# Output projection token by token from the last attention pair on, and half of the second FFN's norm and router moved into its rounds

## The chip, the cores and the metric

The kernel runs on one NeuronCore of a Trainium2 chip. The metric is the device time of one execution in microseconds; before the change it was measured three times. A trace of one further execution shows what each engine did. Names: PE is TensorE (matmul), PEld its weight loads, DVE is VectorE, ACT is ScalarE, POOL is GpSimd, SP issues DMAs.

## The reference, cut to what matters

A "macaron" block on x of 4 batches x 512 tokens x 128 features: half an FFN, attention, half an FFN, each on a layer norm of x.

```
x = x + 0.5 * ffn(layernorm(x))
x = x + attn(layernorm(x))          # 16 heads of 64, softmax, then @ Wo (1024 x 128)
x = x + 0.5 * ffn(layernorm(x))
# ffn: logits = x @ router (8 experts); top 2 of the softmax give the weights of
#   sum over e of w[e] * (silu(x @ w1[e]) @ w2[e]), plus a shared expert
#   sigmoid(x @ gate) * ((silu(x @ g) * (x @ u)) @ down)
```

All is fp32. The attention's quotient is a running one (each block of 64 keys divides by the running sum), and the kernel turns this into one more term of the exponent.

## The kernel before, in words

Each engine has its own instruction stream, written out by hand and run in order; semaphores join them. Nothing is planned at build time, so the order in the code is the order on the engine.

**Phase 0, the first FFN.** For each batch of 512 tokens (4 tiles of 128): DVE makes the norm (`stats_of`, `scales`, `normed`), PE turns the tokens to features by tokens (`turn_x`), ACT copies the result as the high part (`turned`, L412) and DVE takes the low part (`lo`, L691). `logits` is a product of three single-pass matmuls (`three`), its result is copied by ACT, turned back by PE (`turn_logits`, L1071), and `router` on DVE picks the two experts of each token in 13 small dependent steps, with one exponential on ACT (`router_exps`). A round then runs over nine experts of one batch: `hidden` (three matmuls of 512 columns into one of psA's four banks), `silu` on ACT, `second` (L1097: four fp32 matmuls of 128x128, two records each in the trace), and `add` on DVE (L790: four additions into x). `second` runs one expert behind `hidden` (FFN_LAG 1). The tenth `hidden` of a round is the shared expert's other half, which `gate` on DVE multiplies in. `hidden` of a new batch waits for the last `silu` of the batch before.

**Attention.** 64 units (batch times head), two in a `pair_of_units`. For unit u and key tile k the PE makes `scoresT` (L1150) and `add_c` (L1159) into psB[k % 2], ACT takes the exponential (`weighted`, L466) into pT, and the products with v (`first_products`, `last_products`, L1115) sum into psY; ACT copies psY into oT (`output`, L443), features by tokens. The last call of `pair_of_units`, turn 15 and s = 2, has only this tail to do. Of its order, before:

```
scoresT(0, 0)   scoresT(0, 1)   add_c(0, 0)   add_c(0, 1)   last_products()
scoresT(0, 2)   scoresT(0, 3)   add_c(0, 2)   add_c(0, 3)
scoresT(1, 0)   scoresT(1, 1)   add_c(1, 0)   add_c(1, 1)
scoresT(1, 2)   scoresT(1, 3)   add_c(1, 2)   add_c(1, 3)   first_products()
```

**After attention.** For each batch the PE sums eight matmuls of 512 columns with wo as weights (L1314) into a bank of psA, ACT copies it (L604), the PE turns it back in four transposes (`turn_back`, L1306), and DVE adds it to x (L1028) and makes the norm: `stats_of` (L643), `scales` (L658 to L680) and `normed` (L701). `turn_x` of two batches before is put between. When all four batches have their logits, `router(1)` starts for all 16 tiles and finishes batch 0's; the others' steps lie between batch 0's additions.

**Phase 1, the second FFN**, runs four rounds as phase 0 does. `HEAD_START` (4) `hidden` products of batch 0 are made ahead. The results go out by one DMA a batch.

Of the kernel before, what the change touches and what calls it, by code (L numbers as in the profile page):

```python
# [5 lines left out]
def macaron_kernel(nc, x_in, wq_in, wk_in, wv_in, wo_in, router_in, w1_in, w2_in, gate_up_in,  # L6
# [23 lines left out]
    ALU = mybir.AluOpType  # L30
# [26 lines left out]
    with ctx:  # L57
# [100 lines left out]
        zT_ps = sem("zT_ps"); zT_s = sem("zT_s"); z_ps = sem("z_ps"); z_s = sem("z_s")  # L158
# [45 lines left out]
        def wait_normed(eng, norm, b):  # L204

            if norm == 1:
                eng.wait_ge(xn_act_s, B - 2 + b + 1)
            elif norm == 0 and b >= 2:
                eng.wait_ge(xn_act_s, b - 1)
            else:  # L210
                eng.wait_ge(xn_s, b + 1 if norm == 0 else 2 + b + 1)

        def turn_bank(norm, b):
            return psM[:, :] if norm == 1 else psA[:, b, :]
# [182 lines left out]
        def _(act):  # L397
# [27 lines left out]
            def logits(phase, b):  # L425
                act.wait_ge(logit_ps, B * phase + b + 1)
                nc.scalar.activation(logitT[b], (psM, psY)[b % 2][0:NE, :], ACT.Copy).then_inc(logitT_s, 1)

            def router_exps(phase):
                act.wait_ge(rexp_in, phase + 1)  # L430
                lv = rt[:, 1, :].rearrange("p (t e) -> p t e", e=16)
                nc.scalar.activation(lv[:, :, 0:NE], lv[:, :, 0:NE], ACT.Exp).then_inc(rexp_s, 1)
# [133 lines left out]
            router_exps(0)  # L566
# [41 lines left out]
            for b in range(B):  # L608
                if b in (0, B - 1):
                    turned(2, B - 2 + b // (B - 1))  # L610
                logits(1, b)
            router_exps(1)
            for e in range(NE):
                silu(1, 0, e)
            with act.Fori(1, B) as b:
                for e in range(NE):
                    silu(1, b, e)
# [3 lines left out]
        def _(dve):  # L621
# [89 lines left out]
            def router_start(phase):  # L711

                logit, ls, m, sel1, sel2 = rt_rows
                dve.wait_ge(lt_ps, phase + 1)
                step(V.tensor_copy(logit[:, :, 0:NE],
                                   psM[:, 0:TILES * 16].rearrange("p (t e) -> p t e", e=16)[:, :, 0:NE]))
                step(V.tensor_reduce(m[:, :, 8:9], logit[:, :, 0:E], AX.X, ALU.max))
                V.tensor_scalar(ls[:, :, E:NE], logit[:, :, E:NE], -1.0, None, ALU.mult)
                V.tensor_tensor(ls[:, :, 0:E], logit[:, :, 0:E], over_e(m[:, :, 8:9], TILES), ALU.subtract)\
                 .then_inc(rexp_in, 1)  # L720
                last[0] = post(V.tensor_tensor(comb[:, :, 0:E], logit[:, :, 0:E],
                                               over_e(m[:, :, 8:9], TILES), ALU.subtract))

            def router_step(k, phase, first, end):
# [25 lines left out]
                elif k == 9:  # L750
                    dve.wait_ge(rexp_s, phase + 1)
# [12 lines left out]
            def router(phase):  # L764

                router_start(phase)
                started = last[0]
                for k in range(13):
                    router_step(k, phase, 0, 1)
                need(last[0])  # L770
                last[0] = started
# [25 lines left out]
            def first_experts(phase):  # L797
                def others_router(k):
                    if k < 13:
                        router_step(k, phase, 1, B)  # L800

                for e in range(NE):
                    if e == NE - FFN_LAG - 1:
                        gate(phase, 0)
                    add(phase, 0, e, others_router)
                need(last[0])
# [164 lines left out]
            router(0)  # L971
            first_experts(0)
# [52 lines left out]
            for b in range(B):  # L1025
                dve.wait_ge(z_ps, b + 1)
                xb = x[:, b * (QT * D):(b + 1) * (QT * D)]
                V.tensor_tensor(xb, xb, psB[b % 2][:, :], ALU.add).then_inc(z_s, 1)  # L1028

                stats_of(2, b, z_s, b + 1)  # L1030
                if b >= 1:
                    lo(2, b - 1)
                scales(2, b, b + 1)
                normed(2, b, 5 + b)
            lo(2, B - 1)
            router(1)
            first_experts(1)
            with dve.Fori(1, B) as b:
# [7 lines left out]
        def _(pe):  # L1046
# [14 lines left out]
            def logits(phase, b):  # L1061
                pe.wait_ge(xT_lo_s, 2 * B * phase + b + 1)
                if b >= 2:
                    pe.wait_ge(logitT_s, B * phase + b - 1)
                three((psM, psY)[b % 2][:, :], router_hi[:, :], router_lo[:, :],
                      xT_hi[:, b * S:(b + 1) * S], xT_lo[:, b * S:(b + 1) * S]).then_inc(logit_ps, 1)

            def turn_logits(phase):
                pe.wait_ge(logitT_s, B * (phase + 1))
                for t in range(TILES):  # L1070
# [49 lines left out]
            def pair_of_units(i, s, only=None):  # L1120
# [98 lines left out]

                scores(2, 0)  # L1220
# [42 lines left out]
            turn_logits(0)  # L1263
# [37 lines left out]
            def turn_back(b):  # L1301
                pe.wait_ge(zT_s, b + 1)
                if b >= 2:
                    pe.wait_ge(z_s, b - 1)
                for t in range(QT):
                    ins = T.transpose(psB[b % 2][:, t * P:(t + 1) * P], pT[:, b, t * P:(t + 1) * P],  # L1306
                                      ident[:, :])
                ins.then_inc(z_ps, 1)


            for b in range(B):
                pe.wait_ge(o_s, PAIRS * (b + 1))
                for h in range(PAIRS):
                    ins = T.matmul(psA[:, b, :], wo[:, h * D:(h + 1) * D],  # L1314
                                   oT[:, (b * PAIRS + h) * S:(b * PAIRS + h + 1) * S],
                                   start=(h == 0), stop=(h == PAIRS - 1))

                    if h == 0 and b >= 2:
                        turn_x(2, b - 2)
                    if h == 1 and b >= 1:  # L1320
                        turn_back(b - 1)
                ins.then_inc(zT_ps, 1)
            turn_back(B - 1)
            turn_x(2, B - 2)
            for b in range(B):
                if b == B - 1:
                    for j in range(B - 1):
                        hidden(1, 0, j)
                    turn_x(2, B - 1)
                logits(1, b)  # L1330
            turn_logits(1)
            for j in range(B - 1, HEAD_START):
                hidden(1, 0, j)
            for e in range(NE):
                expert(1, 0, e, HEAD_START)
            with pe.Fori(1, B) as b:
# [30 lines left out]
```

## Time and profile before

| | |
|---|---|
| median of three executions | 687.57 us (687.44 to 688.56) |
| the profiled execution's own time | 685.37 us |
| its span, first to last instruction | 683.6 us |
| PE busy | 634.5 us (93%) |
| DVE busy | 529.3 us (77%) |
| ACT busy | 518.8 us (76%) |
| POOL busy | 181.2 us (27%) |
| mean granted TensorE clock | 0.978 of full |

The times are from the span's start. A matmul's duration in the trace is longer than the distance to the next one, since matmuls are pipelined; where a rate matters, read the distance between starts.

### The profile page before, as it was taken

How to read it: one execution, taken by the hardware profiler on the slowest of the kernel's cores; microseconds unless marked ns; L12 is line 12 of the kernel's file. 1: busy time of each engine (PE TensorE's matmuls, PEld its weight loads, DVE VectorE, ACT ScalarE, POOL GpSimd, SP SyncE). 2: the span in 40 equal slices, each digit the busy share in tenths (PEclk: the TensorE clock that was granted, in tenths of full speed). 3: DMA queues.
4: the chain of work that ended last, by engine and by line, in shares of the span. 5: the costliest groups of instructions: out<-in, count | busy, mean ns of one | idle time of the engine just before them, and what ended most of it. 6: DMA issues, size and time to landing. Idle time of an engine off the chain costs nothing.

```text
span 683.6 us, 12457 instructions
## 1 busy us (share of the span) xinstructions
PE 634.5 (93%) x2920; PEld 417.1 (61%) x2920; DVE 529.3 (77%) x1496; ACT 518.8 (76%) x1088; POOL 181.2 (27%) x158
## 2 busy tenths in 40 slices
PE   1899967699999999999999999999999989978997
PEld 0688855455656566565666566565665533447996
DVE  5598778488888888888888888888888860677776
ACT  3534356599999999999999999999999983124332
POOL 4130012133334332333324333243323420000000
PEclk9999997899999999999999999999999999998999
DMA  7122416365768657576575765857668510000001
GB/s 213 45 96 121 108 24 170 100 169 135 209 148 217 165 145 208 149 208 169 146 211 149 200 169 148 221 147 191 178 148 223 144 44 0 0 1 0 17 15 31
DMA packets 82502, 88.57 MB, mean 130 GB/s; under 512 B 8496, under 2 KB 53552, under 8 KB 82352
## 3 DMA queue, kind: packets, MB, share of 16 engines
q1 hardware_dynamic: 79824, 87.06, 47.9%
q10 hardware_dynamic: 2656, 1.25, 0.7%
q8 instruction: 9, 0.15, 0.1%
q14 instruction: 13, 0.11, 0.0%
HBM read 16.98 MB, written 4.19 MB: 31 GB/s over the span
## 4 chain that ended last, share of the span: by engine, by line
PE 75%; ACT 4%; DVE 3%; issue 1%; DMA 1%; SPq 0%; DVEq 0%; ACTq 0%
PE psY L1115 16%; PE psB L1150 10%; PE psA L1134 9%; PE psB L1159 9%; PE psA L1139 8%; PE psM L1050 3%; PE psM L1051 3%; PE psA L1314 3%; PE psM L1052 3%; PE psB L1097 3%; PE psY L1097 2%; PE psA L1052 1%; PE psA L1050 1%; PE psA L1051 1%; ACT pT L466 1%
## 5 line engine op out<-in xcount | busy, mean ns | idle before, releaser
L371 POOL TENSOR_TENSOR half<-e_sb 128x512 f32<-128x512 f32 x128 | 163.1, 1284 | 350.0 <-DVE dd L849 190.9
L829 DVE TENSOR_REDUCE bmax<-psA 128x16 f32<-128x1024 f32 x128 | 155.1, 1212 | 39.7 <-PE psA L1139 36.2
L455 ACT ACTIVATE e_sb<-psA,dd 128x512 f32<-128x512 f32 x256 | 162.5, 691 | 10.1 <-DVE dd L833 8.9
L466 ACT ACTIVATE pT<-psB 128x512 f32<-128x512 f32 x256 | 147.5, 608 | 5.7 <-PE psB L1159 4.9
L1115 PE MATMUL psY<-pT,v_st 128*64 128x512 f32 x512 | 125.4, 612 | 0.0
L1150 PE MATMUL psB<-q_hh,k_hl 128*128 128x512 f32 x256 | 100.1, 431 | 5.9 <-ACT pT L466 5.9
L438 ACT ACTIVATE e_sb<-psA 128x512 f32<-128x512 f32 x72 | 42.6, 597 | 70.9 <-PE psA L1052 69.2
L821 DVE TENSOR_REDUCE bsum<-half 128x16 f32<-128x512 f32 x128 | 84.6, 681 | 4.5 <-POOL half L371 4.2
L1134 PE MATMUL psA<-k_hl,q_hh 128*128 128x512 f32 x256 | 84.6, 412 | 3.4 <-ACT e_sb L455 2.0
L1159 PE MATMUL psB<-q_lc,k_hb 81*128 81x512 f32 x256 | 84.1, 410 | 0.8 <-ACT q_lc L516 0.8
L516 ACT ACTIVATE q_lc<-oT 17x128 fp32r<-17x128 f32 x256 | 78.7, 307 | 4.0 <-DVE oT L890 0.2
L1139 PE MATMUL psA<-k_hb,q_lc 65*128 65x512 f32 x256 | 81.3, 399 | 0.0
L1150 PEld LDWEIGHTS psB<-q_hh,k_hl 128*128 128x128 f32 x256 | 47.9, 189 | 54.4 <-ACT pT L466 25.6
L1115 PEld LDWEIGHTS psY<-pT,v_st 128*64 128x64 f32 x512 | 31.5, 137 | 61.5 <-issue 60.6
L1134 PEld LDWEIGHTS psA<-k_hl,q_hh 128*128 128x128 f32 x256 | 46.8, 193 | 36.2 <-ACT e_sb L455 22.7
L790 DVE SCALAR_TENSOR_TENSOR x<-psB,rt,x 128x128 f32<-128x128 f32 (+1 forms) x192 | 55.7, 343 | 11.7 <-PE psB L1097 10.1
L1159 PEld LDWEIGHTS psB<-q_lc,k_hb 81*128 81x128 f32 x256 | 46.4, 190 | 15.5 <-ACT q_lc L516 10.4
L1139 PEld LDWEIGHTS psA<-k_hb,q_lc 65*128 65x128 f32 x256 | 49.1, 192 | 11.0
L1097 PEld LDWEIGHTS psB<-w,e_sb 128*128 128x128 f32 x384 | 50.1, 193 | 4.8 <-DVE e_sb L779 1.1
L1097 PE MATMUL psB<-w,e_sb 128*128 128x128 f32 x384 | 51.1, 277 | 0.3 <-DVE e_sb L779 0.3
L1050 PE MATMUL psA<-xT_hi,w_hi 128*128 128x512 f32 (+1 forms) x80 | 37.0, 463 | 0.0
L790 DVE SCALAR_TENSOR_TENSOR x<-psY,rt,x 128x128 f32<-128x128 f32 (+1 forms) x96 | 28.4, 344 | 8.4 <-PE psY L1097 7.0
(135 smaller groups left out, 857.7 us busy)
## 6 DMA issues: line engine op xcount, KB each, us to landing
q_hh<-qk_pair SPq DMA_DIRECT2D x128, 128.0 KB, 2.4
k_hl<-qk_pair SPq DMA_DIRECT2D x128, 128.0 KB, 2.4
q_lc<-qk_pair SPq DMA_DIRECT2D x64, 128.0 KB, 2.4
k_hb<-qk_pair SPq DMA_DIRECT2D x64, 128.0 KB, 2.4
w<-w_split SPq DMA_DIRECT2D x32, 256.0 KB, 2.9
v_st<-v_next SPq DMA_DIRECT2D x32, 256.0 KB, 2.7
wv<-w_split SPq DMA_DIRECT2D x16, 256.0 KB, 3.0
xs_hi<-xT_hi SPq DMA_DIRECT2D x15, 256.0 KB, 2.7
```

The lines of the kernel that those rows point to most:

```text
L371: pool.tensor_tensor(half[:, g, :, :], ev[:, :, 0:BLK // 2], ev[:, :, BLK // 2:BLK], ALU.add).then_inc(half_s, 1)
L455: ins = nc.scalar.activation(e_sb[:, g, (q % 2) * S:(q % 2 + 1) * S], psA[:, q, :], ACT.Exp, bias=dd[:, k % 2, q, NBLK - 1:])
L466: nc.scalar.activation(pTs[u_k][:, k, :], psB[k % 2][:, :], ACT.Exp)\
L790: ins = V.scalar_tensor_tensor(xt, y_banks[e % 3][:, t * D:(t + 1) * D], weight, xt, ALU.mult, ALU.add)
L821: V.tensor_reduce(bsum[:, g * 2 * NBLK:(g + 1) * 2 * NBLK], half[:, g, :, :], AX.X, ALU.add).then_inc(bsum_s, 1)
L829: step(V.tensor_reduce(bmax_n[:, g * 2 * NBLK:(g + 1) * 2 * NBLK], psA[:, 2 * g:2 * g + 2, :].rearrange("p t (j k) -> p (t j) k", k=BLK), ...
L1097: ins = T.matmul(y_banks[e % 3][:, t * D:(t + 1) * D], src[:, t * P:(t + 1) * P], w2[:, e * D:(e + 1) * D], start=True, stop=True)
L1115: ins = T.matmul(psY[rows, :], v_st[which][:, k, rows], pTs[h][:, k, :], start=(k == 0), stop=(k == QT - 1))
L1134: T.matmul(psA[:, q, :], q_hh[tn][:, q * P:(q + 1) * P], k_hl[tn][:, :], start=True, stop=False)
L1139: ins = T.matmul(psA[:, q, :], q_lc[tn][0:C0, q * P:(q + 1) * P], k_hb[tn][0:C0, :], start=False, stop=True)
L1150: T.matmul(psB[k % 2][:, :], k_hl[tu][:, k * P:(k + 1) * P], q_hh[tu][:, :], start=True, stop=False)
L1159: T.matmul(psB[k % 2][:, :], k_hb[tu][:, k * P:(k + 1) * P], q_lc[tu][0:CR, :], start=False, stop=True).then_inc(sT_ps, 1)
```

## The change

It does two things.

1. The output projection has oT as weights and wo as the moving operand, so that its result is tokens by features and needs no transpose back and no copy: `out_projection(b, t)` sums eight 128x128 fp32 matmuls for each of 16 token tiles. Batch b's result goes to `z_banks[b]`. Tile 0 of batch 0 is put into attention's last pair, whose order is written out anew; the other 15 follow, with the turns of x and the logits of batches 0 and 1 between them. DVE adds a batch as soon as its bank is done (`attended`).
2. Before the second FFN only batches 0 and 1 are normed and routed. For batches 2 and 3 the scales lie between the additions of round 0, the norm's last step moves from DVE to ACT (`normed` after silu 5 and silu 7 of round 0), and turns, logits and router lie in rounds 0 and 1. Round 1 is written out instead of being the loop's first pass.

```
@@ banks
+        z_banks = (psM, psB[0], psY, psB[1])
+        def logit_bank(phase, b):
+            if phase == 0:
+                return (psM, psY)[b % 2][:, :]
+            return psA[:, 2 + b, :] if b < 2 else psM[:, :]
@@ ACT
-            for b in range(B):
-                if b >= 2:
-                    turned(2, b - 2)
-                act.wait_ge(zT_ps, b + 1)
-                nc.scalar.activation(pT[:, b, :], psA[:, b, :], ACT.Copy).then_inc(zT_s, 1)
+            for b in range(2):
+                turned(2, b)
+                logits(1, b)
-            router_exps(1)
+            router_exps(1, 0, 2)
             for e in range(NE):
                 silu(1, 0, e)
+                if e == 5:
+                    normed(2, 2, 7)
+                if e == 7:
+                    turned(2, 2)
+                    normed(2, 3, 7)
+            for e in range(NE):
+                silu(1, 1, e)
+                if e == 0:
+                    turned(2, 3)
+                if e in (2, 3):
+                    logits(1, e)
+                if e == 5:
+                    router_exps(2, 2, B)
@@ DVE
+            attended(0)
+            scales(2, 0, 1)
+            normed(2, 0, 5)
+            attended(1)
+            scales(2, 1, 2)
+            lo(2, 0)
+            normed(2, 1, 6)
+            attended(2)
+            lo(2, 1)
+            router(1, 0, 2, 2)
+            attended(3)
...
+            for e in range(NE):
+                if e == NE - FFN_LAG - 1:
+                    lo(2, 2)
+                    gate(1, 0)
+                add(1, 0, e, scales_2_3)
+            lo(2, 3)
...
+            for e in range(NE):
+                if e == 4:
+                    router_start(2, 2, B)
+                if e == NE - FFN_LAG - 1:
+                    gate(1, 1)
+                add(1, 1, e, router_2_3)
@@ PE
+            def out_projection(b, t):
+                if t == 0:
+                    pe.wait_ge(o_s, UNITS // 2 if b >= 2 else PAIRS * (b + 1))
+                for h in range(PAIRS):
+                    at = (b * PAIRS + h) * S + t * P
+                    ins = T.matmul(z_banks[b][:, t * D:(t + 1) * D], oT[:, at:at + P],
+                                   wo[:, h * D:(h + 1) * D], start=(h == 0), stop=(h == PAIRS - 1))
+                if t == QT - 1:
+                    ins.then_inc(z_ps, 1)
@@ PE, the last pair
+                    scoresT(0, 0)
+                    pe.wait_ge(v_s, 2 * TURNS)
+                    out_projection(0, 0)
+                    scoresT(0, 1)
+                    add_c(0, 0)
+                    add_c(0, 1)
+                    scoresT(0, 2)
+                    add_c(0, 2)
+                    scoresT(0, 3)
+                    add_c(0, 3)
+                    last_products()
+                    scoresT(1, 0)
+                    scoresT(1, 1)
+                    add_c(1, 0)
+                    add_c(1, 1)
+                    scoresT(1, 2)
+                    add_c(1, 2)
+                    scoresT(1, 3)
+                    add_c(1, 3)
+                    first_products()
@@ PE, after the last products
+            for t in range(1, QT):
+                out_projection(0, t)
+            for t in range(QT):
+                out_projection(1, t)
+            turn_x(2, 0)
+            out_projection(2, 0)
+            out_projection(2, 1)
+            logits(1, 0)
+            out_projection(2, 2)
+            out_projection(2, 3)
+            turn_x(2, 1)
+            out_projection(3, 0)
+            out_projection(3, 1)
+            logits(1, 1)
+            out_projection(3, 2)
+            turn_logits(1, 0, 2)
+            out_projection(3, 3)
+            for j in range(HEAD_START):
+                hidden(1, 0, j)
+            pe.wait_ge(z_s, B)
+            for e in range(NE):
+                expert(1, 0, e, HEAD_START)
+                if e == 7:
+                    turn_x(2, 2)
+            for e in range(NE):
+                expert(1, 1, e)
+                if e == 0:
+                    pe.wait_ge(xT_lo_s, 2 * B + 3)
+                    turn_x(2, 3)
+                if e in (2, 3):
+                    logits(1, e)
+                if e == 4:
+                    turn_logits(1, 2, B)
```

## Rows read from the trace of the kernel before

**Rows 1.** Busy time by stretch (window, length, then engines), granted clock, DMA share, GB/s

```profile
557.00:568.40 11.40, 7.51 (x26) 3.12 (x26) 2.48 (x7) 7.99 (x20) 2.27 (x2) 1.00 0.01 1
568.40:573.70 5.30, 5.30 (x18) 1.48 (x17) 0.00 (x0) 0.95 (x2) 0.00 (x0) 0.68 0.00 0
573.70:604.30 30.60, 30.24 (x86) 13.84 (x84) 15.66 (x79) 3.58 (x6) 0.00 (x0) 1.00 0.00 0
604.30:616.90 12.60, 8.40 (x49) 6.12 (x49) 7.58 (x34) 4.14 (x7) 0.00 (x0) 0.99 0.00 1
616.90:624.50 7.60, 5.76 (x28) 4.92 (x28) 5.76 (x29) 3.79 (x6) 0.00 (x0) 0.57 0.00 0
633.10:678.00 44.90, 44.90 (x308) 41.01 (x307) 32.58 (x112) 16.15 (x27) 0.00 (x0) 1.00 0.06 18
```

**Rows 2.** Timeline of attention's last pair: start, duration, engine, line, idle before

```profile
559.63 0.50 PE L1150 MATMUL psB<-q_hh,k_hl 128*128 128x512 f32 x1 [2.19 <-ACT pT L466]
...
563.40 1.09 ACT L466 ACTIVATE pT<-psB 128x512 f32<-128x512 f32 x2 [1.56 <-PE psB L1159]
...
566.35 1.09 ACT L466 ACTIVATE pT<-psB 128x512 f32<-128x512 f32 x2
...
568.39 5.35 PE L1115 MATMUL psY<-pT,v_st 128*64 128x512 f32 x16
```

**Rows 3.** Groups by line and shape, 573 to 625 us: the output projection

```profile
L1314 PE MATMUL psA<-oT,wo 128*128 128x512 f32 x64 | 28.6, 594 | 0.0
L1314 PEld LDWEIGHTS psA<-oT,wo 128*128 128x128 f32 x64 | 11.7, 190 | 13.2 <-issue 13.2
```

**Rows 4.** Timeline from the first addition of attention to the second FFN

```profile
583.00 0.69 DVE L1028 TENSOR_TENSOR x<-x,psB 128x512 f32<-128x512 f32 x1 [20.64 <-PE psB L1306]
...
587.70 1.12 DVE L701 TENSOR_SCALAR xn<-x,rs 128x128 f32<-128x128 f32 x4
...
592.38 0.67 DVE L691 TENSOR_TENSOR xT_lo<-psA,xT_hi 128x512 fp32r<-128x512 f32 x1
...
616.25 0.78 PE L1071 MATMUL psM<-ident,half 9*128 9x9 f32 x8
...
617.06 0.31 DVE L715 COPY rt<-psM 128x144 f32<-128x144 f32 x1 [3.04 <-PE psM L1071]
...
620.44 2.08 PE L1097 MATMUL psY<-w,e_sb 128*128 128x128 f32 x8 [1.84 <-ACT e_sb L438]
...
621.29 0.17 DVE L761 TENSOR_SCALAR rt<-rt 128x4 f32<-128x4 f32 x1
...
624.53 0.48 PE L1050 MATMUL psA<-xT_hi,w_hi 128*128 128x512 f32 x1
```

**Rows 5.** PE timeline in phase 0: sixteen records of `second`, then `hidden`

```profile
31.04 1.95 PE L1097 MATMUL psB<-w,e_sb 128*128 128x128 f32 x16
32.75 0.48 PE L1050 MATMUL psA<-xT_hi,w_hi 128*128 128x512 f32 x1
```

**Rows 6.** DVE timeline in phase 0: first and last of 14 scale steps between additions

```profile
45.58 0.33 DVE L790 SCALAR_TENSOR_TENSOR x<-psY,rt,x 128x128 f32<-128x128 f32 x1
...
51.10 0.15 DVE L680 SCALAR_TENSOR_TENSOR rs<-rs 128x4 f32<-128x4 f32 x1
```

**Rows 7.** ACT timeline: exponential, table load and silu; `normed` between silus; a steady round

```profile
27.68 0.34 ACT L432 ACTIVATE rt<-rt 128x144 f32<-128x144 f32 x1 [2.39 <-DVE rt L719]
28.04 1.28 ACT L438 ACT_TABLE_LOAD   x1
29.33 1.57 ACT L438 ACTIVATE e_sb<-psA 128x512 f32<-128x512 f32 x3
...
54.26 1.64 ACT L421 ACTIVATE xn<-x,rs 128x128 f32<-128x128 f32 x4
55.81 0.58 ACT L438 ACTIVATE e_sb<-psA 128x512 f32<-128x512 f32 x1
...
640.56 0.60 ACT L438 ACTIVATE e_sb<-psA 128x512 f32<-128x512 f32 x1 [0.99 <-PE psA L1052]
```

More of the change, by code:

```diff
@@ L207, in wait_normed @@
                 eng.wait_ge(xn_act_s, B - 2 + b + 1)
-            elif norm == 0 and b >= 2:
-                eng.wait_ge(xn_act_s, b - 1)
+            elif b >= 2:
+                eng.wait_ge(xn_act_s, b - 1 + (B + 2 if norm == 2 else 0))
             else:
@@ L426, in logits, with router_exps @@
                 act.wait_ge(logit_ps, B * phase + b + 1)
[L427 to L432, printed above, removed]
+                nc.scalar.activation(logitT[b], logit_bank(phase, b)[0:NE, :], ACT.Copy).then_inc(logitT_s, 1)
+            def router_exps(group, first, end):
+                act.wait_ge(rexp_in, group + 1)
+                lv = rt[:, 1, :].rearrange("p (t e) -> p t e", e=16)[:, first * QT:end * QT, 0:NE]
+                nc.scalar.activation(lv, lv, ACT.Exp).then_inc(rexp_s, 1)
             def silu(phase, b, e):
@@ L750, in router_step @@
                 elif k == 9:
-                    dve.wait_ge(rexp_s, phase + 1)
+                    dve.wait_ge(rexp_s, group + 1)
                     V.tensor_scalar(m[:, :, 10:11], ls[:, :, E:NE], 1.0, None, ALU.add)
@@ L762, in router_step, with router @@
                 last[0] = post(ins)
-            def router(phase):
-                router_start(phase)
+            def router(group, first, end, at_once):
+                router_start(group, first, end)
                 started = last[0]
                 for k in range(13):
-                    router_step(k, phase, 0, 1)
+                    router_step(k, group, first, at_once)
                 need(last[0])
@@ L970, in _ @@
             dve.wait_ge(consts_s, NU)
-            router(0)
-            first_experts(0)
+            router(0, 0, B, 1)
+            first_experts()
             stats_of(1, 0, x_s, NE)
@@ L1061, in logits, with turn_logits @@
             def logits(phase, b):
[L1062 to L1065, printed above, removed]
+                if phase == 0:
+                    pe.wait_ge(xT_lo_s, b + 1)
+                    if b >= 2:
+                        pe.wait_ge(logitT_s, b - 1)
+                elif b < 2:
+                    pe.wait_ge(xT_lo_s, 2 * B + b + 1)
+                else:
+                    pe.wait_ge(xT_lo_s, 3 * B)
+                    pe.wait_ge(logitT_s, B + b)
+                three(logit_bank(phase, b), router_hi[:, :], router_lo[:, :],
                       xT_hi[:, b * S:(b + 1) * S], xT_lo[:, b * S:(b + 1) * S]).then_inc(logit_ps, 1)
-            def turn_logits(phase):
-                pe.wait_ge(logitT_s, B * (phase + 1))
-                for t in range(TILES):
+            def turn_logits(phase, first, end):
+                pe.wait_ge(logitT_s, B * phase + end)
+                for t in range(first * QT, end * QT):
                     ins = T.transpose(psM[:, t * 16:t * 16 + NE],
@@ L1299, in _ @@
                 product((PAIRS - 1) % 2, k)
[L1301 to L1332, printed above, removed]
+            for t in range(1, QT):
[3 more added lines that the diff above has]
+            turn_x(2, 0)
```

64 lines of the change are left out of this document (32 added, 32 removed).

## The prediction

> **What bounds the kernel now.** I read first the granted clock and busy time by stretch, since the change touches only the end. The reader is to see five stages in it [rows 1]. In attention's last pair (557 to 568.4 us) PE is busy 7.5 of 11.4 us and ACT 8.0: they hand single tiles to each other. In the 5.3 us of the last products PE is busy throughout, but its clock is 0.68 on average, part of it on the lower level of 1.2 GHz. In the projection (573.7 to 604.3) PE is full at 2.4 GHz. Between 604.3 and 616.9 PE has 8.4 us of work in 12.6, and up to 624.5 it is busy 5.8 of 7.6 us at a clock of 0.57, nearly all at 1.2 GHz. In the rounds PE is full at 2.4 GHz: three of them take 44.9 us, 14.97 each. So PE sets the pace from 573.7 to the end except in the dip from 604.3 to 624.5, and what can be won is idle time and slow clock ahead of the rounds.
>
> Then I read the timeline of that dip for what PE waits on [rows 4]. The last batch passes projection, copy, transposes, addition, norm, turn, low part, logits and router one after the other; the router's first instruction on DVE starts at 617.06, the first `second` at 620.44, and the `hidden` of expert 4, the first that is not made ahead, at 624.53. That last start is my landmark: from it on PE is full to the end.
>
> **The change part by part.** I carry PE's path forward from one place to the next; a difference against the landmark is the gain.
>
> *Rates.* `out_projection` is of the form of `second`: fp32, 128 columns, a new weight load for each record. Sixteen records there take 1.71 us from start to start [rows 5], 0.107 us each; a tile of the projection (8 matmuls, 16 records) is 1.71 us, and 16 tiles are 27.4 us. The form before costs nearly as much: 64 records of 512 columns [rows 3]; their stretch of 30.6 us less the 32 transposes in it (3.4 us) leaves 0.425 us each [rows 1], 27.2 in all. The projection is not made cheaper on PE. What goes is 16 transposes at 0.107 (1.7 us) and a copy on ACT. A round is 30 single-pass matmuls of 512 columns and 72 records of 0.107 (7.7 us), so the former take (14.97 - 7.7) / 30 = 0.242 us; `hidden` and `logits` are 0.73, `second` 0.855, `turn_x` (four records) 0.43.
>
> *The last pair.* Tile 0 (1.71 us) lies behind scoresT(0, 0), where PE is idle for 2.19 us [rows 2], and costs nothing; without that cover it would cost its 1.71. In the old order the exponentials of tiles 2 and 3 start at 563.40, since `last_products` (1.87 us) stands ahead of their scores. Now the scores come first: tile 2's exponential follows tile 1's at once (561.8), tile 3's starts at 562.5 behind its own scores, and both end 1.4 us sooner. The rest of ACT (the c rows of 1.26 us, the output copy) and the second unit's first two exponentials follow 1.35 us sooner (565.0 instead of 566.35 [rows 2]). The split order of scoresT and add_c lets `first_products` begin at 566.65 instead of 568.39. The 16 records of the products take 5.28 us to the next start, of them at 1.2 GHz the larger part; at 2.4 GHz twice the 1.71 us, 3.42. I take the latter, as PE has less idle time ahead of it: the idle 2.19 us are filled. So the projection goes on at 570.1 instead of 573.7.
>
> *Projection to the first `second`.* Three tiles and batch 1's four: 582.1. DVE has batch 0 normed long before (from 575.4 the addition, norm and last step take 5.8 us [rows 4]). Batch 1 reaches DVE at 582.3; addition, statistics and scales take 4.70 (583.00 to 587.70) and batch 0's low part 0.69, as it now stands behind batch 1's scales: 587.7. PE meanwhile has one turn and two tiles (3.85), to 585.9, and waits 1.85 us for that low part in `logits(1, 0)`. Then logits, two tiles, a turn, two tiles, logits, a tile: 598.2. The eight turned logits (0.78 us as a group with its tail [rows 4]) I take at 0.6. The last tile ends at 600.5, and four `hidden` at 603.4. DVE's router starts at 598.8. Before, its instructions from 617.06 to 621.46 took 4.40 us with 16 tiles at the start and 4 after; now it is 8 throughout, the same within 0.1: 603.2. Then it adds batch 3 (0.69), for which PE now waits ahead of `second`: 603.95. Three `second` at 0.855: the landmark is at 606.5 instead of 624.53, 18.0 us sooner. Of this 1.5 us is that three `second` ran at 1.2 GHz (4.09 us).
>
> *What the rounds pay.* They are full on PE, so moved work there is paid: two turns 0.86, two logits 1.46, eight turned logits 0.6, in all 2.9 us. Then the waits.
> Round 0: the 14 scale steps between additions take 5.67 us in phase 0 (45.58 to 51.25 [rows 6]). They start at 605.0, so the scales are there at 610.7; ACT stands in `normed` behind silu 5 since 609.6. Four norm instructions take 1.55 us (54.26 to 55.81 [rows 7]), silu 6 ends at 612.85, and `second` 6 would have started at 612.0: 0.9 us. After it turn, copy (0.60), `normed` (1.55) and silu 8 (0.60) stand in a row, to 617.15, and the next round's first `hidden` waits for that silu. It would have come at 606.5 + 8.63 (18 matmuls and five `second`) = 615.1; the delay is 2.1 with the turn, so 1.7 us of waits.
> Round 1: ACT runs the exponential of the router between silu 5 and silu 6, with a table load on either side. From the end of `hidden` 5: 0.25 to silu, 0.60, 1.28, 0.34, 1.28, 0.60 and 0.05 are 4.40 us; PE has two `second` and two `hidden` in that time, 3.17. The wait is 1.2 us, I take 1.3. DVE's own additions in these rounds (9 x 1.13 us and 0.69 for the gate, some 3 us more for router and low part) stay under the round.
> Together 2.9 + 1.7 + 1.3 = 5.9 us.
>
> *A rule against it.* Silu follows the exponential's end at 28.02 by a 1.28 us load and starts at 29.33, so a switch costs 1.31 us here [rows 7], and I charge this. The Trainium skill (ScalarE: Activation LUTs, What ACT_TABLE_LOAD costs) counts a drain of 1.38 us on top of each load. By the rows the sum stays; by the page two switches would put 2.8 us more into round 1. The phase 0 rows disagree with it.
>
> *Sum.* 18.0 - 5.9 = 12.1 us. The profiled execution's 685.37 us (span 683.6 and 1.8 around it) becomes 673.3. It lies 2.2 us under the median of the three runs, 687.57; the difference goes on that: 675.5.
>
> **Bounds.** Of what the trace of before doesn't show: a 1.2 GHz stretch in the last pair lies between none and the old 1.86 us; I take none, since PE's work there grows by 1.71 and its span shrinks. The waits of the rounds lie between none (3.0 us better: 672.5) and all of ACT's moved work uncovered (two copies, two `normed`, two logit copies, exponential and loads: 1.2 + 3.1 + 1.2 + 0.3 + 2.6 = 8.4, so 5.4 worse: 680.9). Straight code for round 1 in place of a loop pass I take at nothing either way; PE's stream at the old straight round 0 shows no gap of its own at full clock.
>
> **The rivals.**
> *The clock still falls.* Before 568.4 PE had no idle piece longer than 2.19 us in the last pair, yet it fell to 1.2 GHz [rows 1, 2]. If it does so again, 1.8 us are lost: 677.3. For it: the hand-offs between PE and ACT stay. Against: 1.71 of 2.19 us are filled. The Trainium skill (TensorE: Matmul & The Clock Gate, The HAM clock gate) has the clock follow recent activity, by which the fuller stretch would keep it. Chance 0.15.
> *Table switches cost twice their load* (as a wait for ACT's pipeline to be empty would make them): two times 1.28, 2.6 us more in round 1, 678.1. Against: the 1.31 us from exponential to silu [rows 7]. Chance 0.08.
> *Moved work is not covered in the rounds:* hand-offs between three engines, each waiting in order, 680.9. For it: ACT has only 0.99 us idle beside a silu [rows 7]. Chance 0.08.
> *Slower: weight loads bound the token-by-token form.* A load by itself is 0.19 us [rows 3]; if accumulation over eight loads of oT let no load run beside the matmul, each of the 240 records on the path would take 0.19 instead of 0.107, 20 us more: 695.4. It decides from 0.157 us a record on (12.1 / 240 above 0.107). Against: `second` also loads anew each time, at 0.107 [rows 5]. Chance 0.05.
> *It does nothing:* the rounds, full on PE, pay 18 instead of 5.9 us. Nothing in the rows gives such a price; chance 0.03.
>
> **How the numbers follow.** The forecast has 0.61: 675.5, its own range 673.5 to 677. The range of 8 in 10 goes from 672.5 (no waits in the rounds) to 680.9 (all uncovered); outside lie the slower case, the null case and a little below. A measurement of this kernel can tell about 0.2%, 1.4 us. The forecast and the first three rivals are faster by more: 0.61 + 0.15 + 0.08 + 0.08 = 0.92; same 0.03, slower 0.05.
>
> **What would show it.** The last products take 3.5 us at clock 1.00 and end near 570; L1314, L1306 and L604 are gone; a tile of the projection takes 1.71 us; PE waits nearly 2 us in logits of batch 0 and under 1 us ahead of the first `second`, at about 604; the clock is 1.00 from there; the first `hidden` of round 2 comes 18 us sooner less 5.9; in round 0 a wait of PE for silu 6 and silu 8, in round 1 one for silu 6 behind two table loads; two more table loads than before. The prediction is wrong if records of the projection stand over 0.12 us apart, if ACT's normed or DVE's router come more than 2 us late, or if a 1.2 GHz stretch remains ahead of the rounds.

## The result and the profile after

| | before | changed |
|---|---|---|
| median | 688.07 us (687.44 to 689.92, 4 runs) | 678.36 us (676.24 to 678.97, 4 runs) |
| profiled execution: own time, span | 685.37, 683.6 | 677.98, 676.2 |
| mean granted clock | 0.978 | 0.982 |

The ratio is 0.9849, with a 95% interval from 0.9819 to 0.9879: 1.5% faster. The forecast was 675.5 us (687.57 down 12.1, a ratio of 0.982), its range 672.5 to 680.9; the narrower range that the forecast gave itself, 673.5 to 677, was missed by 1.4 us. A later set of executions (r5 below) gave 7.3 us between the medians, so the gain is some 1.2 to 1.5%.

All line numbers are those of the changed kernel now: L1131 is `out_projection`, L1158 `second`, L1176 the products with v, L1211 and L1220 the scores, L1093 to L1095 the three matmuls of `hidden` and `logits`, L474 `weighted`, L1044 the addition of attention. First the busy time by stretch (window, length, PE, PEld, DVE, ACT, POOL, granted clock, DMA share, GB/s), which answers to [rows 1]: the last pair, its last products, the projection, the piece up to the first `second`, three `second`, rounds 0 and 1.

```profile
557.50:570.00 12.50, 9.57 (x44) 4.94 (x42) 2.52 (x8) 8.39 (x20) 2.40 (x2) 1.00 0.00 1
570.00:573.50 3.50, 3.50 (x17) 1.01 (x16) 0.00 (x0) 0.66 (x2) 0.00 (x0) 1.00 0.00 0
573.50:602.70 29.20, 27.85 (x241) 27.22 (x240) 13.19 (x61) 2.96 (x5) 0.00 (x0) 1.00 0.01 1
602.70:608.70 6.00, 5.33 (x37) 4.47 (x36) 4.80 (x21) 3.35 (x5) 0.00 (x0) 1.00 0.00 0
608.70:611.40 2.70, 2.66 (x23) 2.66 (x24) 2.33 (x15) 0.60 (x1) 0.00 (x0) 1.00 0.00 0
611.40:643.00 31.60, 29.71 (x199) 26.07 (x198) 24.24 (x100) 16.89 (x30) 0.00 (x0) 1.00 0.03 10
```

The reader is to see that the dip of before is gone: 20 us from 604.3 to 624.5 with 14.2 us of PE work, 5.8 us of it at a mean clock of 0.57, have become 8.7 us with 8.0 us of work at 1.00. The work is not the same, as batches 2 and 3 have left it. The clock is 1.00 in all these stretches.

The whole difference can be told from four landmarks, all on PE: the start of scoresT(0, 0) in the last pair, the end of the pair's last products (the start of what follows them), the first `second` of phase 1, and the `hidden` of expert 4 (the first not made ahead). "Tail" is all from the first landmark to the end of the span; it leaves out the attention before it, which differs by up to 2.3 us from one execution to the next.

| us | before | changed | difference | forecast |
|---|---|---|---|---|
| last pair, to the end of its products | 16.74 | 15.99 | -0.75 | -3.6 |
| to the first `second` | 46.77 | 35.20 | -11.57 | -12.9 |
| three `second` | 4.09 | 2.70 | -1.39 | -1.5 |
| from `hidden` 4 to the end | 59.07 | 64.76 | +5.69 | +5.9 |
| tail | 126.67 | 118.65 | -8.02 | -12.1 |

The first landmark is at 556.93 us before and 557.55 after, so the profiled spans differ by 7.4. Of the 4.1 us that are missing against the forecast, 2.85 are in the last pair. The timeline of it on PE and ACT (start, duration, engine, line, operation, idle before):

```profile
557.55 0.50 PE L1211 MATMUL psB<-q_hh,k_hl 128*128 128x512 f32 x1
557.88 1.95 PE L1131 MATMUL psM<-wo,oT 128*128 128x128 f32 x16
...
560.23 0.50 PE L1211 MATMUL psB<-q_hh,k_hl 128*128 128x512 f32 x1 [0.40 <-ACT pT L474]
...
561.85 0.58 ACT L474 ACTIVATE pT<-psB 128x512 f32<-128x512 f32 x1
...
562.48 0.50 PE L1211 MATMUL psB<-q_hh,k_hl 128*128 128x512 f32 x1
...
563.14 1.94 PE L1176 MATMUL psY<-pT,v_st 128*64 128x512 f32 x8
...
565.18 1.09 ACT L474 ACTIVATE pT<-psB 128x512 f32<-128x512 f32 x2 [2.76 <-PE psY L1176]
...
569.96 3.65 PE L1176 MATMUL psY<-pT,v_st 128*64 128x512 f32 x16
...
573.54 5.63 PE L1131 MATMUL psM<-wo,oT 128*128 128x128 f32 x48
```

Tile 0 of the projection fills PE's idle piece: 0.40 us are left of 2.19 [rows 2]. But ACT stands still for 2.76 us ahead of the exponential of tile 2. What ends that is `last_products` (psY, L1176), not a score. The line in `weighted` that does it is `if u_k == 0 and k == QT // 2: past(act, o_ps, pair(i, s))`: the exponential of tile 2 writes over a pT which the last products of the pair before still read. In the old order these products stood ahead of the scores of tile 2, and ACT's 1.56 us of idle time there ended with the scores [rows 2]; the wait for the products cost nothing of its own. The changed order puts them behind the scores of tiles 2 and 3, and ACT waits for both.

The 16 records of the last products so start 12.41 us behind scoresT(0, 0), where the forecast had 9.72 and the kernel before 11.46. At full clock the rewritten pair is thus 0.95 us longer than the old one; it is 0.75 shorter in the table only because its 16 records took 3.58 us at clock 1.00 and those of before 5.28, in part at 1.2 GHz.

From the projection to the first `second` (DVE and PE):

```profile
579.00 7.31 PE L1131 MATMUL psB<-wo,oT 128*128 128x128 f32 x64
586.15 0.60 PE L1100 MATMUL psA<-ident,xn 128*128 128x128 f32 x4
...
590.93 0.68 DVE L706 TENSOR_TENSOR xT_lo<-psA,xT_hi 128x512 fp32r<-128x512 f32 x1
...
591.67 0.50 PE L1093 MATMUL psA<-xT_hi,router_hi 128*128 128x512 f32 x1 [1.35 <-DVE xT_lo L706]
...
603.34 0.23 DVE L731 COPY rt<-psM 128x72 f32<-128x72 f32 x1 [4.90 <-PE psM L1121]
...
608.00 0.69 DVE L1044 TENSOR_TENSOR x<-x,psB 128x512 f32<-128x512 f32 x1
...
608.74 1.16 PE L1158 MATMUL psY<-w,e_sb 128*128 128x128 f32 x8 [0.71 <-DVE x L1044]
```

PE waits for batch 0's low part in `logits(1, 0)` and, less, for the addition of batch 3. And the rounds, on ACT, round 0 first:

```profile
614.00 0.60 ACT L446 ACTIVATE e_sb<-psA 128x512 f32<-128x512 f32 x1 [0.99 <-PE psA L1095]
615.43 1.65 ACT L429 ACTIVATE xn<-x,rs 128x128 f32<-128x128 f32 x4 [0.83 <-DVE rs L695]
616.98 1.05 ACT L446 ACTIVATE e_sb<-psA 128x512 f32<-128x512 f32 x2
...
633.45 0.60 ACT L446 ACTIVATE e_sb<-psA 128x512 f32<-128x512 f32 x1 [1.77 <-PE psA L1095]
634.06 1.28 ACT L440 ACT_TABLE_LOAD   x1
635.35 0.27 ACT L440 ACTIVATE rt<-rt 128x72 f32<-128x72 f32 x1
635.64 1.28 ACT L446 ACT_TABLE_LOAD   x1
636.93 1.09 ACT L446 ACTIVATE e_sb<-psA 128x512 f32<-128x512 f32 x2
```

Silu 5 is over at 614.6, the norm of batch 2 waits for the scales until 615.43, and silu 6 starts at 616.98. In round 1 two table loads stand around the exponential. On PE:

```profile
617.61 1.16 PE L1158 MATMUL psY<-w,e_sb 128*128 128x128 f32 x8 [0.47 <-ACT e_sb L446]
...
621.91 0.50 PE L1093 MATMUL psA<-xT_hi,w_hi 128*128 128x512 f32 x1 [0.42 <-ACT e_sb L446]
...
637.58 1.16 PE L1158 MATMUL psY<-w,e_sb 128*128 128x128 f32 x8 [1.00 <-ACT e_sb L446]
```

Those are the three waits of the rounds. Against where PE would have gone on they cost 0.64, 0.67 and 1.18 us, 2.5 together; what is left of the 5.7 us, 3.2, is the moved matmuls.

### The profile page after: what moved, and what is told of

It is laid out like the page before. It is cut to its first block, busy times and chain, and to the rows that moved or that the text cites. A ratio compares the mean times of both kernels' runs of the same rounds, so it can differ in the third digit from the quotient of the medians.

```text
span 676.2 us, 12720 instructions
## 1 busy us (share of the span) xinstructions
PE 631.6 (93%) x3096; PEld 431.7 (64%) x3096; DVE 524.1 (78%) x1475; ACT 521.5 (77%) x1095; POOL 181.0 (27%) x158
## 4 chain that ended last, share of the span: by engine, by line
PE 74%; ACT 5%; DVE 3%; issue 2%; DMA 0%; SPq 0%; POOL 0%; DVEq 0%; ACTq 0%; POOLq 0%
PE psY L1176 16%; PE psB L1211 10%; PE psA L1195 9%; PE psB L1220 9%; PE psA L1200 8%; PE psM L1093 3%; PE psM L1094 3%; PE psM L1095 3%; PE psB L1158 2%; PE psB L1131 2%; PE psY L1158 2%; ACT pT L474 1%; PE psA L1093 1%; PE psA L1094 1%; ACT e_sb L463 1%
## 5 line engine op out<-in xcount | busy, mean ns | idle before, releaser
L474 ACT ACTIVATE pT<-psB 128x512 f32<-128x512 f32 x256 | 147.2, 607 | 8.6 <-PE psB L1220 5.0
L1176 PE MATMUL psY<-pT,v_st 128*64 128x512 f32 x512 | 123.8, 605 | 0.0
L1211 PE MATMUL psB<-q_hh,k_hl 128*128 128x512 f32 x256 | 99.6, 428 | 4.7 <-ACT pT L474 4.6
L1195 PE MATMUL psA<-k_hl,q_hh 128*128 128x512 f32 x256 | 86.4, 420 | 3.4 <-ACT e_sb L463 2.0
L1220 PE MATMUL psB<-q_lc,k_hb 81*128 81x512 f32 x256 | 83.6, 406 | 0.8 <-ACT q_lc L524 0.8
L1200 PE MATMUL psA<-k_hb,q_lc 65*128 65x512 f32 x256 | 83.2, 407 | 0.0
L1211 PEld LDWEIGHTS psB<-q_hh,k_hl 128*128 128x128 f32 x256 | 48.3, 190 | 53.8 <-ACT pT L474 24.7
L1176 PEld LDWEIGHTS psY<-pT,v_st 128*64 128x64 f32 x512 | 31.1, 136 | 59.9 <-issue 59.1
L1220 PEld LDWEIGHTS psB<-q_lc,k_hb 81*128 81x128 f32 x256 | 46.2, 190 | 15.2 <-ACT q_lc L524 10.4
L1158 PEld LDWEIGHTS psB<-w,e_sb 128*128 128x128 f32 x384 | 49.4, 191 | 4.9 <-DVE e_sb L795 1.3
L1158 PE MATMUL psB<-w,e_sb 128*128 128x128 f32 x384 | 50.6, 276 | 0.3 <-DVE e_sb L795 0.3
L1093 PE MATMUL psA<-xT_hi,w_hi 128*128 128x512 f32 (+1 forms) x80 | 36.6, 457 | 0.4 <-ACT e_sb L446 0.4
L806 DVE SCALAR_TENSOR_TENSOR x<-psY,rt,x 128x128 f32<-128x128 f32 (+1 forms) x96 | 28.7, 344 | 8.8 <-PE psY L1158 8.6
```

The lines of the kernel that those rows point to most:

```text
L474: nc.scalar.activation(pTs[u_k][:, k, :], psB[k % 2][:, :], ACT.Exp)\
L806: ins = V.scalar_tensor_tensor(xt, y_banks[e % 3][:, t * D:(t + 1) * D], weight, xt, ALU.mult, ALU.add)
L1158: ins = T.matmul(y_banks[e % 3][:, t * D:(t + 1) * D], src[:, t * P:(t + 1) * P], w2[:, e * D:(e + 1) * D], start=True, stop=True)
L1176: ins = T.matmul(psY[rows, :], v_st[which][:, k, rows], pTs[h][:, k, :], start=(k == 0), stop=(k == QT - 1))
L1195: T.matmul(psA[:, q, :], q_hh[tn][:, q * P:(q + 1) * P], k_hl[tn][:, :], start=True, stop=False)
L1200: ins = T.matmul(psA[:, q, :], q_lc[tn][0:C0, q * P:(q + 1) * P], k_hb[tn][0:C0, :], start=False, stop=True)
```

## The experiments

Each median is given with its ratio to the kernel before, run beside it on the same chip; the stage that an edit touches is read from its trace by the landmarks, which agree within 0.2 us where nothing differs. All edits are to the changed kernel.

**e1: last products first.**

```
                     add_c(0, 1)
+                    last_products()
                     scoresT(0, 2)
                     add_c(0, 2)
                     scoresT(0, 3)
                     add_c(0, 3)
-                    last_products()
```

> The changed kernel with one move in attention's last pair: last_products stands ahead of scoresT(0, 2) again, tile 0 of the projection stays behind scoresT(0, 0). Theory: ACT's exponential of tile 2 waits for the last_products (it writes over a pT they read), so the new order delayed it. Then, counted from the start of scoresT(0, 0), the 16 records of the last products end after 14.5 us instead of 16.0, at clock 1.00, and the kernel takes about 1.4 us less than the changed one (677 us). Rival: the pair is held by the hand-offs between PE and ACT whatever the order; then 16.0 us and no difference.

678.07 us (675.82 to 679.52), ratio 0.9856 (0.983 to 0.9883); pair 16.16 us, tail 118.91. As a time it is no difference, but the trace shows both halves of what happened:

```profile
564.79 0.99 PE L1211 MATMUL psB<-q_hh,k_hl 128*128 128x512 f32 x2 [0.21 <-ACT pT L474]
566.56 0.73 PE L1220 MATMUL psB<-q_lc,k_hb 81*128 81x512 f32 x2 [0.78 <-ACT q_lc L524]
...
568.19 0.63 PE L1220 MATMUL psB<-q_lc,k_hb 81*128 81x512 f32 x1
568.61 0.63 PE L1211 MATMUL psB<-q_hh,k_hl 128*128 128x512 f32 x1
569.04 0.63 PE L1220 MATMUL psB<-q_lc,k_hb 81*128 81x512 f32 x1
569.60 4.52 PE L1176 MATMUL psY<-pT,v_st 128*64 128x512 f32 x16
```

scoresT(0, 0) starts at 557.89, so the second unit's scores start 6.90 us behind it, where the changed kernel has 8.29 (565.84), and add_c(1, 0) 8.67 instead of 10.06: 1.39 us sooner each, as the wait on the products asks (1.5 were expected for the pair). Then, from 568.2 on, single-pass matmuls of 512 columns start 0.43 us apart instead of 0.23, and the 16 records take 4.5 us: the granted clock is 0.50 from 568 to 571, the level of 1.2 GHz, and the fall took the gain. Without it the pair would be 15.99 less 1.39, 14.60 us (an estimate; e8 below measures it). The wait is shown; the clock became the open question.

**e2: the pair as before, tile 0 behind it.** The written-out order of the last pair is left out, and `for t in range(QT)` follows the last products.

> The changed kernel with the whole last pair in its order of before, and tile 0 of the projection behind the last products. Theory: tile 0 in PE's idle piece is what keeps the clock at 2.4 GHz; without it the 16 records take 5.3 us instead of 3.6, and the pair with the tile behind it ends 18.5 us after the start of scoresT(0, 0), against 16.0 in the changed kernel: 2.5 us slower than that. Rival: the clock there doesn't hang on the tile; then the 16 records take 3.6 us, pair and tile end after 16.8, 0.8 us slower than the changed kernel.

681.78 us (680.33 to 685.4), ratio 0.9924 (0.9898 to 0.995). The pair's last products end after 17.55 us, and the stage behind them is one tile longer (36.96 instead of 35.20): tail 122.0, 3.35 longer than the changed kernel's. Busy time by stretch, the pair and its last products:

```profile
556.00:568.40 12.40, 8.71 (x26) 3.81 (x24) 2.48 (x8) 8.24 (x20) 2.34 (x2) 0.85 0.01 1
568.40:573.60 5.20, 5.20 (x18) 1.48 (x17) 0.00 (x0) 0.79 (x2) 0.00 (x0) 0.69 0.00 0
```

The clock fell here too, earlier than in the kernel before. So the rewritten pair is worth about 3.3 us in these traces: 1.8 is the hidden tile, and the rest, 1.56, is 2.5 us of clock less the 0.95 by which the new order is longer at full clock. The measured 19.3 us for pair and tile are above both expected values. That tile 0 keeps the clock up isn't shown by this: one profile with the tile and one without can't tell it from chance.

**e3: part 1 alone.** Projection and pair as changed; `turn_bank`, `logit_bank`, norm, logits and `router(1, 0, B, 1)` for all four batches ahead of the rounds, and round 1 in the loop.

> Part 1 alone: projection token by token and the new last pair, but all four batches are normed and routed ahead of the second FFN, as before. Theory: what is won is the transposes, the copy and a little in the last pair; the router's idle piece and the 1.2 GHz stretch stay. First second about 42.5 us after the last products' end (46.8 before), landmark hidden of expert 4 about 4 us behind it, about 4.9 us faster than before: 683 us. Rival: the projection's form gives all of the gain and the move into the rounds gives back what it wins; then as fast as the changed kernel, 678 us.

**e4: part 2 alone.** Projection in the old form with copy and `turn_back`, the pair as before, batches 2 and 3 inside the rounds.

> Part 2 alone: projection, copy and turn back as before (features by tokens), last pair as before, but batches 2 and 3 are normed and routed inside rounds 0 and 1. Theory: the dip ahead of the rounds shrinks and the clock stays at 2.4 GHz: first second at 39 us after the last products' end instead of 46.8, landmark 2.7 behind it instead of 4.1, rounds 5.7 us longer: 3.7 us faster than before, 684 us. Rival: the rounds' extra work eats it all; then 688 us.

| us | e3, part 1 | e4, part 2 | changed |
|---|---|---|---|
| median, ratio | 686.34, 0.9972 (0.9942 to 1.0003) | 682.49, 0.9923 (0.9899 to 0.9947) | 678.36, 0.9849 |
| last pair | 16.00 | 16.74 | 15.99 |
| to the first `second` | 43.11 | 37.94 | 35.20 |
| three `second` | 5.14 | 2.67 | 2.70 |
| `hidden` 4 to the end | 59.20 | 65.16 | 64.76 |
| tail against 126.67 before | -3.22 | -4.16 | -8.02 |

The parts nearly add in the traces (7.4 of 8.0). Part 1 alone leaves the dip: its clock from 602 to 617 and from 617 to 623 us is

```profile
602.00:617.00 15.00, 9.60 (x47) 6.59 (x45) 9.33 (x43) 5.75 (x10) 0.00 (x0) 0.84 0.00 0
617.00:623.00 6.00, 5.94 (x27) 5.85 (x28) 4.70 (x24) 1.58 (x4) 0.00 (x0) 0.54 0.00 0
```

and its three `second` take 5.14 us. Its 12 executions lie between 680.5 and 689.7 us, far apart. Part 2 alone keeps the clock up ahead of the rounds and pays 6.1 us in them. Both theories held in kind; part 1 was less than expected (3.2 in the trace and 1.3 in the median, instead of 4.9), part 2 more (4.2 and 5.2, instead of 3.7). By the medians the parts add less closely, 6.5 of 9.7 us, and the profiled execution of e3 (683.15) is one of its faster ones. In e4 the addition of batch 3 also stands ahead of the router.

**r5: the changed kernel again.**

> The changed kernel once more, unaltered, with a second profile. Theory: where the clock falls in attention's last pair is a matter of the order (the changed order keeps it, the old one doesn't); then the 16 records of the last products take 3.6 us again and the tail, from scoresT(0, 0) of the last pair to the end of the span, is 118.6 us again. Rival: the fall comes by chance from one execution to the next; then a fall may show here, and the tail is up to 2 us longer.

680.22 us (676.22 to 684.08), ratio 0.9884 (0.9846 to 0.9921); pair 16.01 us, tail 118.75. This profile has no fall of the clock in the pair, but the next three kernels, which leave the pair as it is, answer the question the other way.

**e5: no table switch in round 1.**

```
-                nc.scalar.activation(lv, lv, ACT.Exp).then_inc(rexp_s, 1)
+                nc.scalar.activation(lv, lv, ACT.Copy if group == 2 else ACT.Exp).then_inc(rexp_s, 1)
```

> The changed kernel with a copy in place of the exponential in the router of batches 2 and 3 (their routing weights are then not softmax weights), so that ACT needs no table load in round 1. Theory: PE's wait for silu 6 in round 1 (1.0 us in the changed kernel's trace) comes of the two table loads and goes; tail 117.6 us instead of 118.6. Rival: the wait is the router's own chain on DVE; then the copy waits as long and the tail stays 118.6.

One execution. This kernel leaves out the exponential of the routing weights of batches 2 and 3, so its output is not the block's; only its time is of use. From `hidden` 4 to the end: 63.59 us instead of 64.76 (64.87 in r5). The wait for silu 6 is gone and was 1.2 us: the table loads, as the theory has it. The tail, however, is 122.01, since the pair took 20.56.

**e6: the norm of batch 3 behind silu 8.** In ACT's order only `turned(2, 2)` stays behind silu 7, and `normed(2, 3, 7)` follows the loop of round 0.

> The changed kernel with ACT's normed of batch 3 behind silu 8 of round 0 instead of ahead of it. Theory: the first hidden of round 1 waits for silu 8, which stands behind turn, copy and normed; with normed behind it PE's wait there (some 0.5 us) goes, and the turn of batch 3 in round 1 finds its norm ready; tail 118.1 us. Rival: the wait moves to the turn of batch 3 or to the gate; then 118.6.

One execution. From `hidden` 4 to the end: 64.11 us, 0.65 to 0.76 less; nothing else grew. Pair 17.57, tail 119.55.

**e7: logits of batch 0 one tile later.**

```
             out_projection(2, 1)
-            logits(1, 0)
             out_projection(2, 2)
+            logits(1, 0)
             out_projection(2, 3)
```

> The changed kernel with logits(1, 0) one tile of the projection later (behind out_projection(2, 2)). Theory: PE's longest idle piece (1.35 us) is the wait for batch 0's low part, which DVE makes behind batch 1's scales; one tile (1.8 us) covers it and the tail is 117.3 us. Rival: DVE's router and the addition of batch 3 end the wait ahead of the first second anyway, and it grows by what is won; then 118.6.

One execution. To the first `second`: 33.54 us instead of 35.20, 1.66 less, all of the wait and a little more. The pair took 20.48, tail 121.56. Its pair and last products by stretch:

```profile
558.30:573.20 14.90, 12.11 (x42) 5.74 (x40) 2.53 (x8) 8.57 (x20) 2.40 (x2) 0.79 0.01 1
573.20:578.80 5.60, 5.60 (x17) 1.51 (x16) 0.00 (x0) 0.60 (x1) 0.00 (x0) 0.64 0.00 0
```

So the same pair, with the same instructions, took 15.99, 16.00 and 16.01 us at full clock (changed kernel, e3, r5), 17.57 with one fall (e6) and 20.5 with two (e5, e7). My theory that the order decides fell; its rival held. The fall comes in some executions and not in others. It can account for up to 4.6 of the 8 us between which the changed kernel's own executions lie (676 to 684); what the rest is isn't shown. The start of the pair itself moves by 2.3 us from one profile to the next, and attention has an earlier stretch, from 100 to 140 us, with a mean clock of 0.59 and 0.83 in the changed kernel's trace and 0.74 and 0.83 in the one of before. With the old order the clock fell in the pair in all three profiles (before, e2, e4).

**e8: a fuller pair.** The products first as in e1, and tile 1 of the projection in pieces where PE still waits.

```
                     scoresT(1, 0)
+                    out_projection(0, 1, range(0, 2))
                     scoresT(1, 1)
+                    out_projection(0, 1, range(2, 6))
                     add_c(1, 0)
                     add_c(1, 1)
+                    out_projection(0, 1, range(6, 8))
                     scoresT(1, 2)
```

> The changed kernel with a fuller last pair: last_products ahead of scoresT(0, 2) as before, and tile 1 of the projection in pieces of 2, 4 and 2 matmuls where PE waits (behind scoresT(1, 0), ahead of add_c(1, 0), ahead of scoresT(1, 2)). Theory: the falls of the clock in this pair come of its idle pieces, so with fewer of them they go, and the earlier products are kept; the pair ends at most 15 us after scoresT(0, 0), one tile (1.8 us) is out of the stretch behind it, tail about 116 us; the median falls by 3 to 5 us against the changed kernel of the last call. Rival: the pieces only delay the scores behind them, or the clock falls all the same; pair 16 us or more and tail 117.5 us or more.

**675.05 us** (673.51 to 675.48), ratio 0.9807 (0.9784 to 0.983); pair 14.60 us, stage behind it 33.38, tail 115.56.

```profile
557.40:568.40 11.00, 10.37 (x58) 6.92 (x56) 2.52 (x8) 8.29 (x20) 2.41 (x2) 1.00 0.01 1
568.40:572.00 3.60, 3.60 (x17) 1.06 (x16) 0.00 (x0) 0.77 (x2) 0.00 (x0) 1.00 0.00 0
```

PE is busy 10.4 of 11 us, against 9.6 of 12.5 in the changed kernel. The clock stays up, and the five executions lie within 2 us. At 14.60 us the pair is as long as e1's would be at full clock, so the pieces cost it nothing. Pair, tail and median came out as expected. The cause given, that the falls come of the idle pieces, can hold for one of the two falls at most. The pieces start 7.2 us behind scoresT(0, 0):

```profile
564.66 0.61 PE L1131 MATMUL psM<-wo,oT 128*128 128x128 f32 x4
```

The first of the two falls comes before that, 5.3 to 5.5 us behind scoresT(0, 0) by the granted clock of e5, e7 and e10. In e10 the eight records of `last_products` then take 3.6 us instead of 1.9:

```profile
563.74 3.58 PE L1176 MATMUL psY<-pT,v_st 128*64 128x512 f32 x8
```

Pieces that come later can't prevent it. If it is kept away by more than chance, it is by the order: with the products first (before, e1, e2, e4, e8, e9) no profile has a fall sooner than 8.7 us behind scoresT(0, 0), and three of the seven with the changed order have. The later fall, 8.7 to 12.4 us behind, is the one that the pieces may prevent: it is in eight of the eleven profiles without them, and e8 and e9 don't have it.

**e9: all three.** e8 with the edits of e6 and e7.

> e8_fill with logits(1, 0) one tile later and normed of batch 3 behind silu 8 as well. Theory: the three waits are apart from one another and their gains add: 1.65 and 0.7 us off e8_fill's, tail about 113.6 us, about 674 us. Rival: with PE sooner at the router, DVE becomes what ends last ahead of the first second, and less than 1 us is left of the two.

**673.70 us** (672.83 to 674.0), ratio 0.9789 (0.9767 to 0.9811): the fastest. Pair 14.62, to the first `second` 31.77, from `hidden` 4 64.18, tail 113.27; 113.6 was expected. The gains add.

**e10: two waits, the pair as changed.** e6 and e7 together.

> The changed kernel with its own last pair, logits(1, 0) one tile later and normed of batch 3 behind silu 8. Theory: 35.2 to 33.5 us from the pair's end to the first second, 64.8 to 64.1 from the landmark on, so 2.3 us less than the changed kernel where the clock stays up in the pair (tail 116.3); the spread of some us between executions stays, as the pair is unaltered. Rival: less than 1 us, if PE's wait ahead of the first second grows.

679.01 us (676.53 to 681.62), ratio 0.9854 (0.9829 to 0.988). Stages 33.56 and 64.10, as forecast, and again a pair of 20.60 us with two falls. Set beside e9, which has both edits too, it gives the price of the pair: 5.3 us between the medians, of it 3.2 for the shorter pair at full clock and the tile in it; the other 2.1 fit falls of the clock in some of e10's executions, of which only the profiled one is seen.

## Why the prediction was right, and where it missed

The direction, the place and the range were right; the gain was 9.7 us between the medians and 8.0 in the traces where 12.1 was forecast. That the range held is in part luck: its 5.4 us on the slow side were reckoned for uncovered work of ACT in the rounds, which came out as forecast, and what used them up was 2.85 us in the last pair and 1.35 in the stage behind it. For the pair the bounds named the clock's 1.86 us and nothing for the order. Step by step:

- *The projection is no cheaper on PE, the gain is idle time and slow clock:* right in kind. A record of it takes 0.112 us (64 in 7.15 us, 579.00 to 586.15), not 0.107. I had read the distance of 16 records up to the next start [rows 5], where the start of the following single-pass matmul is drawn too early: 611.44, 611.75 and 611.99 are 0.31 and 0.24 apart, where others of the kind are 0.23. A round bears it out: 72 records at 0.112 and 30 at 0.23 are 14.96 us, 14.97 measured. Of the 15 tiles behind the pair 12 lie on the path and three beside DVE's work, so this is 1.0 us of the 1.35 by which the stage to the first `second` was missed; the router adds 0.26. The 32 transposes in the projection of before were misread: of its 86 records [rows 1] 64 are the projection's, so some 20 are left. The old form takes 0.434 us a record (20 in 8.69 us, 573.67 to 582.36), 27.8 in all instead of 27.2, against 28.7 for the new one. The sum doesn't use that number.
- *The last pair, 3.6 us:* this step failed; it gave 0.75. The exponentials of tiles 2 and 3 did not move up but down: ACT waits for `last_products` before it writes over pT, a wait that stands in the kernel's code and that I didn't follow through the new order. They start 7.63 us behind scoresT(0, 0), where the forecast had 4.87 and the kernel before 6.47. e1 has back the 1.39 us that the wait cost the second unit's scores, and no more: with the products first, ACT waits 1.34 us for the scores behind them, and the exponentials start at 6.25. Of the 1.6 us by which the forecast had moved them up, the old order of products and scores gives 0.2. The term of the clock, 1.86 us, came out at 1.70 in this profile and paid for the loss; that it did is luck, as the next point shows.
- *The rival "the clock still falls", 0.15:* it is not an either-or. In seven profiles with the changed pair it fell in four, in three of them by more (4.5 to 4.6 us) than the 1.8 I gave it and in one by 1.6. So the chance was far too small, and the prediction's own sign of being wrong, a stretch of 1.2 GHz ahead of the rounds, stands in four of the seven. With PE busy 10.4 of 11 us the clock stayed at 1.00 (e8). The Trainium skill (TensorE: Matmul & The Clock Gate, The HAM clock gate) has the clock follow recent activity, and e8 agrees. But activity within the pair doesn't tell the executions apart: up to its first fall e10's PE was busy 4.61 of 5.56 us, and the changed kernel's, which didn't fall there, 4.60 of 5.55. What decides between them stays open. What makes the pair of e8 and e9 hold is in part open too: order and pieces together are seen in two profiles, the order with tile 0 but without the pieces in one (e1). That it holds is borne out by the times: the five executions of e8 lie within 2.0 us and those of e9 within 1.2, those of e10, with the changed pair, within 5.1.
- *PE waits for the low part, 1.85 us:* 1.35 idle in the row, 1.66 by what e7 won. *The router, 4.4:* 4.66 (603.34 to 608.00). *The addition of batch 3 ahead of the first `second`:* there, PE idle 0.71.
- *The dip and its slow clock go:* right; e3 shows that without the second part both stay, and e4 that the second part alone removes the slow clock.
- *The rounds pay 5.9:* 5.7 in the trace. Its terms are a little off: matmuls 3.2 (2.9 forecast), silu 6 and silu 8 of round 0 1.3 (1.7), silu 6 of round 1 1.2 (1.3); e5 and e6 took two of them away one by one.
- *Table loads:* from silu 5's end at 634.05 to silu 6 at 636.93 are 2.88 us for two loads and an exponential of 0.27, 1.30 for each switch, as the rows of before had it. The Trainium skill (ScalarE: Activation LUTs, What ACT_TABLE_LOAD costs) adds a drain to each load. The trace doesn't agree here: beside the exponential and two loads of 1.28 the 2.88 us leave 0.05.
- *Slower by bound weight loads:* no. A load is 0.19 us by itself, but the records are 0.112 apart, so loads and matmuls overlap.

## What to carry to other kernels

When an order is rewritten, follow each wait of the other engines through the new order, and above all those for a buffer that comes free: they cost nothing only as long as the reader stands ahead. Small independent pieces of the next stage (here two matmuls at a time) placed in the idle pieces of a hand-off between engines won their own time (1.8 us for a tile), and together with the products first they kept the clock up in both profiles that had them. A kernel whose executions lie 8 us apart may have a place where the clock falls in some of them; compare the same stage over several profiles before a single one is believed.

## What the runs showed of the hardware that was not expected

The same instructions of a 16 us stretch took 15.99 to 20.60 us in seven profiles, and they differ in where TensorE's granted clock stood at 1.2 or 2.4 GHz. Stages at full clock with the same instructions repeat within 0.2 us. And the distance from a group of fp32 matmuls to a single-pass matmul behind it reads some 0.09 us too short in the trace (16 records: 1.70, against 0.112 each); why isn't shown.
